# Second convolution stage: the low part of z and two products of each strip made by GpSimd

## The diff under test

A block for GpSimd (`@block.gpsimd`) is added to `conv_ffn`. It takes over `split_lo` and both calls of `hidden`, with the same operands, waits and semaphore signals; VectorE's program loses them. On GpSimd the order in round r is the two products of strip r - 1, then the low part of strip r + 1.

```diff
+        @block.gpsimd
+        def _(pool):
+            def split_lo(s):
+                pool.wait_ge(s_hi, s + 1)
+                pool.tensor_tensor(lo_sb[:, s % 2, :, :], zp_sb[:, :, :], hi_sb[:, s % 2, :, :].bitcast(F32), ALU.subtract
+                                  ).then_inc(s_lo, 1)
+
+            def hidden(s, part):
+                pool.wait_ge(s_gelu, 2 * s + part + 1)
+                if s > 0:
+                    pool.wait_ge(s_y, 2 * s)
+                by_window = lambda t: t.rearrange("p y (g x) -> p y g x", x=16)
+                gate = acc_sb[:, s % 2, part, :, :]
+                if part == 0:
+                    pool.wait_ge(s_tap, taps_done(s, 2))
+                    other = acc_sb[:, s % 2, 2, :, :]
+                else:
+                    pool.wait_ge(moved.sem_of(s), moved.count(s))
+                    other = moved_sb[:, s % 2, :, :]
+                pool.tensor_tensor(h_sb[:, part, :, :, :].rearrange("p g y x -> p y g x"), by_window(gate), by_window(other),
+                                  ALU.mult).then_inc(s_h, 1)
+
+            for r in range(-1, n_strips + 1):
+                if r >= 1:
+                    hidden(r - 1, 0)
+                    hidden(r - 1, 1)
+                if r + 1 < n_strips:
+                    split_lo(r + 1)
+
         @block.vector
         def _(dve):
...
-            def split_lo(s):
-                dve.wait_ge(s_hi, s + 1)
...
-            def hidden(s, part):
-                dve.wait_ge(s_gelu, 2 * s + part + 1)
...
                     if r >= 1:
-                        if n in (2, 4):
-                            hidden(r - 1, n // 2 - 1)
-                        elif n in (14, 16):
+                        if n in (14, 16):
                             weigh(r - 1, n // 2 - 7)
                         elif n in (20, 23):
                             out(r - 1, n // 23)
-                    if n == 8 and r + 1 < n_strips:
-                        split_lo(r + 1)
```

More of the change, by code:

```diff
@@ L1525, in tap @@
                                          ).then_inc(s_tap, 1)
-            def split_lo(s):
-                dve.wait_ge(s_hi, s + 1)
-                dve.tensor_tensor(lo_sb[:, s % 2, :, :], zp_sb[:, :, :], hi_sb[:, s % 2, :, :].bitcast(F32), ALU.subtract
-                                  ).then_inc(s_lo, 1)
-            def hidden(s, part):
-                dve.wait_ge(s_gelu, 2 * s + part + 1)
[L1534 to L1545, removed]
             def weigh(s, half):
```

## The computation

```python
def _mffn(x, in_w, dw3, dw5, out_w, fW):
    t = _conv1x1(x, in_w)
    x1, x2 = (t[:, :192], t[:, 192:])
    d1 = _dwconv(x1, dw3)                      # 3x3, depthwise
    x_gate, x1_2 = (d1[:, :128], d1[:, 128:])
    x2 = _dwconv(x2, dw5)                      # 5x5, depthwise
    y = jax.nn.gelu(x_gate, approximate=False) * jnp.concatenate([x1_2, x2], axis=1)
    y = _conv1x1(y, out_w)
    ...                                        # 8x8 patches
    f = jnp.fft.rfft2(p) * fW
    p = jnp.fft.irfft2(f, s=(P, P))
    ...
```

## Baseline

| | |
|---|---|
| time, median of 3 runs | 12494.77 us (12482.23 to 12496.88) |
| profiled execution, its own time | 12489.21 us |
| profiled execution, span | 12487.4 us |
| PE busy | 11938.1 us (96%) |
| DVE (VectorE) busy | 8823.2 us (71%) |
| ACT (ScalarE) busy | 5930.3 us (47%) |
| POOL (GpSimd) busy | 3133.3 us (25%) |
| taps, line 1524 | 3744.3 us, 3072 of 1276 ns |
| span of the stage's low-part operands on PE | 3861.8 to 8365.8 us |

### Its profile

How to read it: one execution, slowest core, us unless ns; L and a number is a source line. 1 busy time by engine, 2 the same in 40 slices (tenths; PEclk the granted TensorE clock), 3 DMA queues, 4 the chain that set the end, 5 groups by cost and what they waited for, 6 DMA issues and landing times. The chain is left out here.

```text
span 12487.4 us, 166352 instructions
## 1 busy us (share of the span) xinstructions
PE 11938.1 (96%) x56692; PEld 8126.6 (65%) x56692; DVE 8823.2 (71%) x11711; ACT 5930.3 (47%) x9627; POOL 3133.3 (25%) x2564
## 2 busy tenths in 40 slices
PE   9999999999999999999999999989999998888888
PEld 3334998346666777777777777768888996333333
DVE  6665112794447999999999999988887885333332
ACT  5553000667775333333333333335554445666666
POOL 4443000149982000000000000003333333433343
PEclk9999999999999999999999999999999999988888
DMA  4444322479995333333333333333433333333333
GB/s 122 116 116 107 76 74 76 135 200 319 324 319 150 88 86 88 86 85 86 88 88 87 88 85 86 88 91 125 147 129 129 122 122 105 105 107 102 101 101 95
DMA packets 1186324, 1512.71 MB, mean 121 GB/s; under 512 B 90464, under 2 KB 976480, under 8 KB 1156704
## 3 DMA queue, kind: packets, MB, share of 16 engines
q1 hardware_dynamic: 1185504, 1502.07, 42.3%
HBM read 861.53 MB, written 505.96 MB: 110 GB/s over the span
## 5 line engine op out<-in xcount | busy, mean ns | idle before, releaser
L1524 DVE SCALAR_TENSOR_TENSOR conv_ffn()_acc<-conv_ffn()_t,all_w,conv_ffn()_acc 128x1024 f32<-128x1024 f32 x3072 | 3744.3, 1276 | 2.3 <-ACT conv_ffn()_acc L1475 2.3
L1407 PE MATMUL psum<-conv_ffn()_hi,conv_hi 128*128 128x512 f32 x3840 | 1837.9, 479 | 0.0
L1468 ACT ACTIVATE conv_ffn()_t<-psum 128x434 f32<-128x434 f32 (+1 forms) x1152 | 613.9, 533 | 2280.0 <-PE psum L1393 2280.0
L1876 POOL TENSOR_TENSOR line_attention(row,)_sq<-line_attention(row,)_ct 128x512 f32<-128x512 f32 x256 | 266.6, 1042 | 5116.4 <-ACT line_attention(row,)_ct L1816 5115.6
L1409 PE MATMUL psum<-conv_ffn()_hi,conv_lo 128*128 128x512 f32 x3840 | 1517.5, 395 | 0.0
L1408 PE MATMUL psum<-conv_ffn()_lo,conv_hi 128*128 128x512 f32 x3840 | 1517.0, 395 | 0.0
L2236 DVE SCALAR_TENSOR_TENSOR ffn()_o<-psum,all_w,ffn()_x 128x128 f32<-128x128 f32 x1024 | 288.4, 344 | 1264.4 <-PE psum L2111 1264.4
L1393 PE MATMUL psum<-conv_ffn()_zx,all_w 128*128 128x434 f32 (+1 forms) x2304 | 1026.7, 527 | 13.0 <-DMA conv_ffn()_zx<-scratch_z 11.9
L1408 PEld LDWEIGHTS psum<-conv_ffn()_lo,conv_hi 128*128 128x128 f32 x3840 | 726.0, 189 | 266.8 <-issue 150.5
L1407 PEld LDWEIGHTS psum<-conv_ffn()_hi,conv_hi 128*128 128x128 f32 x3840 | 724.4, 189 | 266.3 <-issue 150.7
L1409 PEld LDWEIGHTS psum<-conv_ffn()_hi,conv_lo 128*128 128x128 f32 x3840 | 721.6, 188 | 176.1
(11 more groups left out here) (311 smaller groups left out, 24826.2 us busy)
## 6 DMA issues: line engine op xcount, KB each, us to landing
conv_ffn()_zp<-scratch_z SPq DMA_DIRECT2D x128, 780.0 KB, 4.2
conv_ffn()_zx<-scratch_z SPq DMA_DIRECT2D x512, 162.5 KB, 3.6
scratch_z<-project_out()_z SPq DMA_DIRECT2D x128, 520.0 KB, 5.8
gram()_g<-scratch_glob SPq DMA_DIRECT2D x256, 258.0 KB, 3.9
project_out()_g<-scratch_glob SPq DMA_DIRECT2D x256, 258.0 KB, 6.1
project_in()_x<-x SPq DMA_DIRECT2D x256, 256.0 KB, 2.8
project_out()_l<-scratch_gated SPq DMA_DIRECT2D x256, 256.0 KB, 7.0
project_out()_x<-x SPq DMA_DIRECT2D x256, 256.0 KB, 7.2
```

The source lines that it names most:

```text
L1407: pe.matmul(out, k.conv_hi[:, n, :], z(hi_sb), start=first, stop=False)
L1468: act.activation(t_sb[:, s % 2, part, :, :].rearrange("p r x -> p (r x)")[:, a:b], ps_t[n % 2][:, 0:b - a], ACT.Copy).then_inc(s_tc, 1)
L1524: dve.scalar_tensor_tensor(acc, window(s, part, t), weight(part, t), acc, ALU.mult, ALU.add).then_inc(s_tap, 1)
```

## Expected

VectorE and TensorE were taken as both nearly full in the convolution stage. VectorE loses 4.2 us of work and gains 7.9 us of waits a strip: 128 x 3.7 = 474 us, giving 12,970 us, between 12,780 and 13,650.

## Measured

Run time went up by 5.9%.

The changed kernel took 13,227.7 us (median of 4 runs, 13,226.5 to 13,229.8) against 12,495.8 us before: ratio 1.0588, 95% interval 1.0570 to 1.0606, so 732 us slower. The profiled execution took 13,226.5 us, its span is 13,224.7 us (12,487.4 before). Up to 3857 us the two traces agree, and what comes after the stage takes 4126.7 us against 4121.4, so nearly all of the difference, some 732 us, lies in the convolution stage.

A forecast was written before the change was run, and what follows sets the result against it.

The forecast's parts named there:

- VectorE and TensorE were both nearly full: Convolution stage: VectorE's taps and products never waited; TensorE lost 3.5 us of 300 waiting for VectorE's frequency product.
- TensorE alone could give back only 0.4 us a strip: Convolution stage: if GpSimd worked beside VectorE for nothing, TensorE would limit next and only its 0.4 us would come back.
- VectorE would be rid of 4.2 us a strip: Convolution stage: moving the low part and two products takes 36.1 us in 8.54 strips off VectorE, 4.2 us a strip.
- the engines would take turns: Convolution stage: VectorE and GpSimd instructions with two SBUF tensors each run one after the other; GpSimd's share is 8.4 us.
- GpSimd would cost 7.9 us of waits after 0.5 us were hidden: Convolution stage, per strip: no tap runs during GpSimd's 8.4 us, except 0.5 us hidden under VectorE's PSUM-fed instructions.
- The sum, plus 3.7 us a strip, 12,970 us: Convolution stage: VectorE loses 4.2 us of work and gains 7.9 us of waits; 128 strips make 474 us.
- GpSimd might be shut out by taps without gaps: Convolution stage: back-to-back taps keep GpSimd out, products come late, TensorE stands at its projection; about 45 us a strip, 13,700 us.
- The way to a faster kernel: Convolution stage: exclusion doesn't hold for taps, or GpSimd lands where VectorE would stand; 51 us back, 12,444 us; faster chance 0.06.

## Afterwards

### Why the time came out as it did, and where the prediction missed

The changed kernel is 732 us slower mainly because GpSimd's instructions and VectorE's taps exclude each other; both read two SBUF tensors. Each strip GpSimd makes two products (2.4 us each) and a low part (3.5 us), and three of VectorE's taps become longer by 1.86, 2.14 and 3.27 us. VectorE had no idle time, so it gave away 4.0 us of work a strip and got 7.3 us of blocked time back. With three such instructions added on GpSimd, used by nobody, and all the work left on VectorE, the kernel took 13,512 us against 12,490.8: the loss does not need work that comes late from GpSimd.

On top comes a turn of waits. VectorE reached its frequency product later, TensorE stood 3.7 us for it and then ran 5.4 us at a granted clock of 0.53, and VectorE waited 2.5 us for the back transform, 300.6 us in the stage. From TensorE's frequency matmul to its back transform it took 8.96 us against 6.60 before, so the slow clock accounts for 2.36 us of that wait. With VectorE's frequency products four taps earlier the wait was 0.6 us in the stage and the time 12,896.9 us. In the steady strip: -4.0 + 7.3 + 2.4 = +5.7 us, which is 40.95 against 35.27. 128 such strips would be 730 us. The stage's start, where one low part took 39 us instead of 3.5, adds some 25 us by an estimate (VectorE's first frequency product came 29.7 us later than before, of which one strip's 5.7 are counted already), and the mean strip after it took 40.8 us, a little less than the one shown.

Point by point:

- That VectorE and TensorE were both nearly full, and that TensorE alone could give back only 0.4 us a strip: the first stood, and the gain was not put to a test, since GpSimd never worked beside the taps for nothing.
- That VectorE would be rid of 4.2 us a strip: 4.0. The forecast added durations; neighbours overlap by about 0.08 us, so starts are the better measure (the products 1.14 us each, the low part 1.70).
- That the engines would take turns, read from one collision in another stage (VectorE's subtraction 3.28 us instead of 1.22): this was the main cause. The one row was a rare one: of the 128 such subtractions the median took 1.222 us, and there it was GpSimd that was held up (median 3.446 us instead of 2.4). Both orders show the exclusion. The Trainium skill's page "SBUF — State Buffer", section "Who interferes with whom", has the rule that a VectorE instruction with two SBUF inputs contends with a GpSimd instruction that reads SBUF. The trace agrees: three taps a strip, each with two SBUF inputs, were 1.86, 2.14 and 3.27 us longer. VectorE's addition out of PSUM, beside which GpSimd's first product began, kept its 0.69 us.
- That GpSimd would cost 7.9 us of waits after 0.5 us were hidden: 7.3 in the steady strip. Only 0.35 us of the first product lie under the addition before it. The rest of the difference was not foreseen: each blocked tap ended about 1.1 us after GpSimd's instruction, not a full tap of 1.28 us after it, which gives back about 0.6 us over three taps.
- The sum, plus 3.7 us a strip, 12,970 us: this step failed. It held TensorE to be free to follow, as it had been made to wait 0.4 us a strip before. But VectorE's longer block put its frequency product behind TensorE's need, and the answer to that came back with a slow clock: 2.4 us a strip that the sum left out. Without them it forecast 474 us; with VectorE's frequency products four taps earlier, where that wait is gone, 401 to 406 us were measured (against the two medians of the kernel before), so the rest of the sum was right to within a fifth.
- That GpSimd might be shut out by taps without gaps, giving 45 us a strip (128 x 9.9 us more would be 13,760 us, not the 13,700 us put down): in the steady strips it was let in after the tap then running. At the stage's start it was shut out through more than 29 taps, which the loop does not repeat.
- The way to a faster kernel, that taps would not be blocked: excluded. Taps beside GpSimd were longer in the changed kernel and in all four variants, and the fastest of these, with the low part alone on GpSimd, took 12,782.7 us.

### What to carry to other kernels

Before work moves from VectorE to GpSimd, look at what both read: if the instructions on both take two SBUF tensors and VectorE has no idle time, expect nearly the whole of GpSimd's durations back as waits of VectorE (here 7.3 us of 8.3). The move then loses if GpSimd needs longer for the work than VectorE did (here 7.3 us for 4.0). Then follow the longer engine once round the loop: who waits for its next result, and what state TensorE's clock is in when it comes back. The order of instructions could repair the second part of the loss here (331 of 732 us by moving two small products four taps), and it left the first part as it was.

### What the runs showed of the hardware

- Which engine gets in is not simply who asks next. In the steady strip an instruction of GpSimd that came in mid-tap began right after that tap (2.91 us for a product of 2.4). At the start one came 8.6 us into an unbroken run of taps and took 39.07 us: it got nothing until the run of 37 was over. With the low part alone on GpSimd the same instruction took 25.89 us at the start, and with the products alone a product took 14.24 us; both ended their wait only after VectorE had made an instruction other than a tap. In the steady strips such an instruction, or a blocked tap, lay at most two taps back. Why that makes a difference was not tried. The Trainium skill's page "SBUF — State Buffer", section "SBUF: two separate sides", says that whichever of the two starts first holds the pair of SBUF ports that they share for its whole instruction, while the other blocks. That would be one tap; here some 29 more went by, and the measurement decides.
- A wait does not always lower TensorE's clock. After 3.7 us it ran at 0.53 for 5.4 us; in the kernel before, after 0.40 us, and with the frequency products earlier, after one of 2.59 us, the next microseconds were at 1.00. Nor does the length of the wait alone decide: with the products alone on GpSimd a wait of 2.10 us, shorter than that, was followed by 3.7 us at 0.54.
- What a GpSimd instruction that reads only one SBUF tensor does beside a tap was not tried: those that were added all read two.
